# Three kinds of start in one kernel: products side by side on three banks, a tile loaded in the stage before, and first loads in another order

### What does this kernel compute?

```
qkv = x @ Wqkv;  q: 32 heads x 32,  k, v: 32 each
scores = q k^T / sqrt(32) + slope_h * (pos_k - pos_q), causal
a = softmax(scores) v                     (heads side by side: 1024)
y = layernorm(x + a @ Wo)
w_q = quantize_dequantize(weight)         (groups of 128, scale = absmax / 7)
out = layernorm(y + y @ w_q^T + bias)
```

### What does the change do?

**Projection.** Three banks hold products instead of four. Ahead of the loop stands `first_products`: products 0, 1 and 2 of chunk 0 run side by side, block by block of k, each on its bank, and wait only for the piece of `wq_lo` that they need. In chunk 0 DVE takes out products 0 to 2 first, and its quantizer's parts stand two products later. PE's and DVE's loops are edge loops (two turns written out at either end).

**Attention.** SP loads k and the first half of q, then distance, then the rest. The constants are issued by ACT. PE waits for the first four transfers only, then for the others where they are needed; DVE waits for distance. Turn 0 of step 0 stands behind piece 15 instead of behind all but the last few. The reciprocals of `early` are stored in the last step, and the loads of the last stage's first tile (`at_first`, `recip_first`) follow them there. The reciprocal of `late` and its store move to the last stage.

**Last stage.** `at_in` and `recip` have two buffers; loads run two tiles ahead. x of tile 0 and the loads of tile 1 come first, then ident, `ff_lo`, bias. DVE normalizes and splits tiles 0 and 1 ahead of the loop, then takes `late`'s reciprocal. SP's part is written out in full and waits for the sums of tile t - 1 before it loads x of tile t + 1.

```diff
-    mm_ring, tr_ring = Ring(MM, 4), Ring(TR, 4)
+    mm_ring, tr_ring = Ring(MM, 3), Ring(TR, 4)
...
+            def first_products():
+                for k in range(KT):
+                    pe.wait_ge(wq_lo_done, k + 1)
+                    for c in range(3):
+                        if k == 0:
+                            pe.wait_ge(mm_free, mm_ring.free(0, c))
...
+                        for n, (w, xt) in enumerate(((wq_hi, xt_hi), (wq_hi, xt_lo), (wq_lo, xt_hi))):
+                            last = nc.tensor.matmul(o, w[:, k, cols], xt[:, 0, k, :], start=(k == 0 and n == 0),
+                                                    stop=(k == KT - 1 and n == 2))
...
-            pe.wait_ge(wq_lo_done, KT)
             pe.wait_ge(tr_free, TR + KT)
+            first_products()
...
                 for c in range(MM):
-                    product(t, u, c)
-                    if c == 1:
+                    if not (first and c < 3):
+                        product(t, u, c)
+                    if c == (3 if first else 1):
...
-                    if c == 0:
+                    n = c - 2 if first else c
+                    if n == 0:
                         group_scales(t)
-                    if c <= 3:
-                        quotients(t, c // 2, c % 2 == 0)
-                    elif c == 4:
+                    if 0 <= n <= 3:
+                        quotients(t, n // 2, n % 2 == 0)
+                    elif n == 4:
                         fake_quantized(t)
...
-    first_maxima = [(0, x) for step in order for ahead, x in step if ahead] + [(0, ("turn", 1))]
+    half = BPH * HPG
+    first_maxima = [(0, ("piece", n)) for n in range(half)] + [(0, ("turn", 0))]
+    first_maxima += [(0, ("piece", n)) for n in range(half, len(pieces))] + [(0, ("turn", 1))]
...
-            pe.wait_ge(consts_in, 16 * 6)
-            pe.wait_ge(loaded[0], LOADS)
+            pe.wait_ge(first_in, 16 * (3 + 1))
             for w, item in first_maxima:
+                if item == ("turn", 0):
+                    pe.wait_ge(consts_in, 16 * 5)
+                if item == ("piece", half):
+                    pe.wait_ge(loaded[0], LOADS)
...
                 put_att(sp, t, 0)
+                if last:
+                    sp.wait_ge(recip_done, 1)
+                    sp.dma_start(early_d[1], early[:, :]).then_inc(recip_stored, 16)
+                    sp.wait_ge(recip_stored, 16)
+                    load_attended(sp, att_d, recip_d, at_first, recip_first, at_loaded[0], 0)
...
-            sp.dma_start(late[:, :], late_d[0]).then_inc(sums_back, 16)
-            sp.wait_ge(recip_done, 1)
-            sp.dma_start(early_d[1], early[:, :]).then_inc(recip_stored, 16)
-            sp.wait_ge(recip_done, 2)
-            sp.dma_start(late_d[1], late[:, :]).then_inc(recip_stored, 16)
-            sp.wait_ge(recip_stored, 32)
+            sp.dma_start(late[:, :], late_d).then_inc(late_in, 16)
...
+            normalize(0, 0, 0)
             split_lo(0, 0)
+            normalize(1, 1, 0)
+            split_lo(1, 1)
+            dve.wait_ge(late_in, 16)
+            nc.vector.reciprocal(late[:, :], late[:, :]).then_inc(late_done, 1)
...
                     sp.wait_ge(at_lo_done, t + 1)
-                    load(t + 1, 1 - u)
+                    if not first:
+                        sp.wait_ge(y_sum, t * HV)
+                    load_x(t + 1, 1 - u)
+                if not last and not before_last:
+                    load_at(t + 2, u)
```

More of the change, by code:

```diff
@@ L152, in layer @@
         w3_in = [ctx.enter_context(nc.semaphore(n)) for n in ("fo_hi_in", "fo_lo_in", "ff_hi_in")]
+        at_first = ctx.enter_context(nc.sbuf_tensor("at_first", [P, KT, P], fp32))
+        recip_first = ctx.enter_context(nc.sbuf_tensor("recip_first", [P, KT, P], fp32))
+        late = ctx.enter_context(nc.sbuf_tensor("late", [P, P], fp32))
+        at_loaded = [ctx.enter_context(nc.semaphore(f"at_loaded{n}")) for n in range(2)]
+        late_in, recip_stored = (ctx.enter_context(nc.semaphore(n)) for n in ("late_in", "recip_stored"))
         attend(nc, distance, qrows, krows, ident_h, slope_h, q_hi_d, q_lo_d, k_d, v_d, att_d, sums_d, recip_d,
-               wo_d, wf_d, w3, w3_in)
-        finish(nc, x, bias, ident_h, att_d, recip_d, wf_d, w3, w3_in, out)
+               wo_d, wf_d, w3, w3_in, at_first, recip_first, at_loaded, late, late_in, recip_stored)
+        finish(nc, x, bias, ident_h, att_d, recip_d, wf_d, w3, w3_in, at_first, recip_first, at_loaded, late, late_in, recip_stored, out)
 def project(nc, x, wqkv, wo, wf, qscale_h, ident_h, q_hi_d, q_lo_d, k_d, v_d, wo_d, wf_d):
@@ L477, in body @@
             def body(t, u, i):
-                last = isinstance(t, int) and t == NCH - 1
+                first, last = isinstance(t, int) and t == 0, isinstance(t, int) and t == NCH - 1
                 dve.wait_ge(wo_hi_done, t + 1)
@@ L953, in _ @@
         def _(dve):
[L954 removed]
+            dve.wait_ge(distance_in, 16)
             def reduce_item(w, item):
@@ L1003, in _, with load_attended, finish @@
             evacuate(ITS - 1, 1)
-            dve.wait_ge(sums_back, 32)
-            nc.vector.reciprocal(late[:, :], late[:, :]).then_inc(recip_done, 1)
-def finish(nc, x, bias_h, ident_h, att_d, recip_d, wf_d, w3, w3_in, out):
+def load_attended(sp, att_d, recip_d, at_in, recip, loaded, t):
+    sp.dma_start(at_in[:, :, :], att_d[:, :, bass.ds(t * P, P)].rearrange("g p q -> p g q")).then_inc(loaded, 16)
+    b, at = t // (S // P), (t % (S // P)) * P
+    for h in range(HPG):
+        src = recip_d[bass.ds(b * NG, NG), h, bass.ds(at, P)]
+        sp.dma_start(recip[h * D:(h + 1) * D, :, :], src[None, :, :].to_broadcast([D, NG, P])).then_inc(loaded, 16)
+def finish(nc, x, bias_h, ident_h, att_d, recip_d, wf_d, w3, w3_in, at_first, recip_first, at_loaded, late, late_in, recip_stored, out):
     NT = T // P
@@ L1121, in body @@
                 product(o_ps, o_done, at, (wo_hi, wo_lo), 0)
+                if isinstance(t, int) and t == 1:
+                    pe.wait_ge(ident_in, 16)
                 if not first:
@@ L1186, in _, with normalize @@
         def _(dve):
-            def normalize(t):
-                dve.wait_ge(at_loaded, (t + 1) * 16 * (1 + HPG))
-                nc.vector.tensor_tensor(at_in[:, :, :], at_in[:, :, :], recip[:, :, :], ALU.mult).then_inc(at_norm, 1)
+            def normalize(t, u, i):
+                dve.wait_ge(at_loaded[u], i * (16 * (1 + HPG)) + 16 * (1 + HPG))
+                nc.vector.tensor_tensor(at_in[u][:, :, :], at_in[u][:, :, :], recip[u][:, :, :], ALU.mult).then_inc(at_norm, 1)
             def split_lo(t, u):
                 dve.wait_ge(at_hi_done, t + 1)
-                nc.vector.tensor_tensor(at_lo[:, u, :, :], at_in[:, :, :], raw(at_hi[:, u, :, :]),
+                nc.vector.tensor_tensor(at_lo[:, u, :, :], at_in[u][:, :, :], raw(at_hi[:, u, :, :]),
                                         ALU.subtract).then_inc(at_lo_done, 1)
@@ L1259, in body @@
                 sum_and_stats(t, u, 0, 0)
-                if not last:
-                    normalize(t + 1)
+                if not first and not last:
+                    normalize(t + 1, 1 - u, i + u)
                 if not first:
```

103 lines of the change are left out of this document (58 added, 45 removed).

### Where does the old version spend its time?

How to read it: one execution, slowest core, us unless ns; L and a number is a source line. 1 busy time by engine, 2 the same in 40 slices (tenths; PEclk the granted TensorE clock), 3 DMA queues, 4 the chain that set the end, 5 groups by cost and what they waited for, 6 DMA issues and landing times. The chain is left out here.

```text
span 2376.7 us, 37626 instructions
## 1 busy us (share of the span) xinstructions
PE 2262.6 (95%) x12600; PEld 1535.1 (65%) x12600; DVE 1607.4 (68%) x4666; ACT 996.7 (42%) x1944; POOL 906.8 (38%) x558
## 2 busy tenths in 40 slices
PE   5999999959999999999999999994999999999998
PEld 4777777735555555555555555534888888888886
DVE  5777777657778777878778787742555565565654
ACT  3222222136777777777777777770011011010110
POOL 0000000006777787877777787770101101011010
PEclk8999999959999999999999999997999999999999
DMA  5554545356323333233332333225323323333230
GB/s 211 167 172 163 172 163 177 133 127 211 91 67 76 91 86 85 64 85 91 87 74 69 91 86 91 53 101 171 104 83 96 97 80 106 83 94 98 84 101 27
DMA packets 176808, 255.85 MB, mean 108 GB/s; under 512 B 15118, under 2 KB 104846, under 8 KB 176162
## 3 DMA queue, kind: packets, MB, share of 16 engines
q1 hardware_dynamic: 176674, 254.18, 37.2%
HBM read 166.04 MB, written 87.03 MB: 106 GB/s over the span
## 5 line engine op out<-in xcount | busy, mean ns | idle before, releaser
L966 DVE CUSTOM_DVE_ANT_0 unused<-pa,distance 128x512 bf16<-128x512 f32 (+3 forms) x1536 | 772.6, 554 | 242.4 <-PE pa L811 238.9
L944 ACT ACTIVATE probs<-pa,slope 128x512 f32<-128x512 f32 (+3 forms) x1536 | 765.8, 592 | 261.4 <-PE pa L834 122.3
L789 POOL TENSOR_TENSOR probs<-probs 128x1024 f32<-128x1024 f32 x252 | 673.2, 2671 | 89.3 <-ACT probs L944 63.0
L811 PE MATMUL pa<-k,ff_hi 96*128 96x512 f32 (+1 forms) x1008 | 319.6, 375 | 26.0 <-DMA slope<-in_c_slope 24.8
L1178 POOL TENSOR_TENSOR yb<-y,bias 128x1024 f32<-128x1024 f32 x32 | 77.4, 2420 | 667.7 <-DVE z L1201 631.2
L848 PE MATMUL pa<-probs,v 128*32 128x512 f32 (+3 forms) x3072 | 300.4, 493 | 2.3 <-issue 2.0
L834 PE MATMUL pa<-ff_hi,k 116*128 116x512 f32 (+1 forms) x798 | 300.0, 415 | 0.1
L811 PEld LDWEIGHTS pa<-k,ff_hi 96*128 96x128 f32 x1008 | 186.4, 194 | 145.1 <-DVE mx L966 84.8
L295 PE MATMUL ps<-xt_hi,wq_hi 128*128 128x512 f32 (+1 forms) x576 | 229.7, 399 | 26.9 <-DVE wq_lo L392 15.7
L1088 PE MATMUL pf<-fo_hi,at_hi 128*128 128x512 f32 x512 | 203.7, 398 | 32.4 <-DVE at_lo L1193 32.4
L775 POOL TENSOR_SCALAR_AFFINE_SELECT probs<-probs 128x512 f32<-128x512 f32 x256 | 158.6, 637 | 194.4 <-ACT probs L944 194.4
(11 more groups left out here) (110 smaller groups left out, 2986.1 us busy)
## 6 DMA issues: line engine op xcount, KB each, us to landing
ff_hi<-q_hi_d SPq DMA_DIRECT2D x84, 256.0 KB, 4.8
x_in<-in_L_attn_hidden_states SPq DMA_DIRECT2D x8, 2048.0 KB, 8.7
q_hi_d<-q_hi SPq DMA_DIRECT2D x64, 256.0 KB, 2.0
q_lo_d<-q_lo SPq DMA_DIRECT2D x64, 256.0 KB, 2.3
att_d<-att SPq DMA_DIRECT2D x64, 256.0 KB
at_in<-att_d SPq DMA_DIRECT2D x32, 512.0 KB, 4.3
recip<-recip_d SPq DMA_DIRECT2D x128, 128.0 KB, 5.6
x_in<-in_L_attn_hidden_states SPq DMA_DIRECT2D x32, 512.0 KB, 7.9
```

Of the source, the lines that this page charges most:

```text
L789: nc.gpsimd.tensor_tensor(o, o, probs[:, source % PR, h0:h1, 0:N], ALU.add).then_inc(add_done, 1)
L811: nc.tensor.matmul(bank[:, 0:keys], q3[u][0:3 * D, qb // BPH, h, qb % BPH * P:(qb % BPH + 1) * P], k3[u][0:3 * D, k0:k0 + keys], start=Tru ...
L944: nc.scalar.activation(probs[:, n % PR, h, 0:N], sc_ps[sc_ring.bank[use]][:, at:at + N], ACT.Exp, scale=slope[:, bass.ds(g * HPG + h, 1)]) ...
L966: nc.vector.tensor_tensor_reduce(out=unused[:, use % MXB, 0:keys], in0=bank[:, 0:keys], in1=distance[:, d0:d0 + keys], scale=1.0, scalar=- ...
```

### How fast was the old version?

| | us |
|---|---|
| three runs | 2375.4, 2377.4, 2378.5 (median 2377.37) |
| the profiled execution | 2378.41 |
| its span | 2376.7 |
| TensorE busy | 2262.6 (95%) |
| projection | 0 to 484.9 |
| attention | 484.9 to 1609.3 |
| last stage | 1609.3 to 2376.7 |

### What was predicted before the run?

TensorE was taken as fully busy within stages, with time to win only where stages begin and at the chunks' ends. Terms 11.4 + 5.5 + 17 = 34 us off the median 2377.4 gave 2343.5 us, range 2334 to 2354.

### What happened to the run time?

| | before | after |
|---|---|---|
| median of four runs, us | 2377.8 (2375.4 to 2378.5) | 2347.8 (2347.6 to 2351.2) |
| the profiled execution's span | 2376.7 | 2345.9 |
| attention's first issue | 484.9 | 470.1 |
| last stage's first issue | 1609.3 | 1590.5 |

A forecast was written before the change was run, and what follows sets the result against it.

The forecast's parts named there:

- (c): Projection chunks: weights' block lands some 4 us later, three banks bind, TensorE waits 1.6 us in seven chunks; 2354, chance 0.10.
- (e): Projection chunks: quantizer starts so late that product 4 waits more than 4.9 us for bank 1; above 2382, chance 0.02.
- (g): Projection, first chunk: turning three banks with every third matmul keeps it at 1.2 GHz; about 2360, chance 0.01.
- (a): Attention's last stores aren't held up by the first tile's loads; last stage starts 3.4 us earlier; 2340, chance 0.15.
- (b): Projection start: the first products' overlap is kept because DVE finds the time; 9 us more, 2335, chance 0.08.
- (f): Last stage: first tile isn't in at its start, TensorE starts only some 3 us earlier; 2354, chance 0.02.
- (d): Last stage: small loads of tiles 1 and 2 take 5 us longer in new company; 2348.5, chance 0.12.
- The ring's term: Projection, chunks' ends: with three banks all seven waits for q_lo go, 11.1 us, at cost 0.
- The start's term: Projection start: 12 of the 15.7 us wait filled, but lost to bank 0 and DVE's last quantizing step; 0.3 left.
- the price of ACT's constants: Attention's start: ACT's 480 KB beside the awaited loads cost 2.1 us, at the worst 4; the start gains 5.5.
- Only 0.95 us before the old 1609.35: Last stage starts at 1608.4, only 0.95 us earlier, as attention's last stores queue behind the first tile's loads.
- 17: Last stage, up to the first product with ff_hi: 18 us gained, or 16.4 with a low start; bounds 12 and 21.

The follow-up runs named there:

- ring3_only: The kernel before with three banks for the products instead of four; 2364.3 us, ratio 0.9942.
- before_wo_split: The kernel before with the load of fo_lo (4 MB) issued in attention's step 1 instead of step 0; 2375.5 us, ratio 0.9986.
- after_again: The kernel after once more, unchanged; 2348.0 us (2344.8 to 2350.4).
- consts_late: The kernel after, but ACT issues attention's 480 KB of constants only when distance has landed; 2349.5 us, ratio 0.9884.
- wf_store_early: The kernel after, but in the projection's last chunk SP issues W_f's last block before waiting for the last q product; 2345.4 us, ratio 0.9862.
- stores_first: The kernel after, but SP issues the loads of the last stage's first tile behind attention's last stores; 2348.0 us, ratio 0.9871.
- consts_on_sp: The kernel after, but SP issues attention's constants, ident behind distance, the others behind q's second half; turn 0 waits for ident alone; 2344.4 us, ratio 0.9857.
- best1: The kernel after with five edits: quantizer's parts earlier, W_f's last block stored earlier, constants from SP, fo_lo in step 1, turned_lo ahead of normalize; 2328.4 us, ratio 0.9782.

### Why was the prediction right where it was, and where not?

**Right:** the direction, the range, and the chain of each start. The products side by side (19.4 to 37.4), the lead that is lost to bank 0 and to DVE's last step, the ring without new waits, turn 0's bubble (DVE's first reduction to the first score 26.5 us, before 25.9), the last stage's first product 4.3 us into it (forecast 3.9) and the second tile 15.5 us behind it (forecast 15), the idle time and low start ahead of ff_hi. Rivals (c) and (e) are refuted by ring3_only, (g) by the granted clock of 1.00 from 24 to 37 us, (a), (b) and (f) by the traces. The total was closer than its parts: terms that were 3.4 and 2.6 us too small and 4.0 and 2.9 too large made up for each other, and that is luck. The time of rival (d), 2348.5, is the one measured, but not for its reason: tile 1's loads were in 13.4 us after the stage's first issue, where I had 12.7, and tile 2's 32.7, where I had 31.5.

**Projection, 3.4 us too little.** The ring's term was mis-sized: 12.4 to 12.7, not 11.1, because I priced a wait at its idle time alone. The start's term too: 2.3 to 2.4, not 0.3. Two steps failed there. "Whose load lands at 38.47 as before": Wo's block was in 1.2 us earlier. And DVE's chain from k_lo to its last quantizing step took 36.9 us, not 38.1. So it ended 2.5 us earlier, at 77.06, and the transposes came before 78, which the prediction had named as the sign that DVE's chain was wrong. The low clock took 1.6 us, about as assumed. The second step can be relied on: the chain took 36.8 to 37.2 us wherever its order was this one. The first can't: over thirteen traces, before and after, Wo's block lands anywhere between 36.4 and 38.4 us, and TensorE's wait for k_lo in the nine with `first_products` on three banks is between 2.1 and 4.9 us.

**Attention's start, 4 us too much.** The step that failed is the price of ACT's constants: 2.1 us, "at the worst the 4 us that they took at the end". They cost 5.5 to 5.8, measured by taking them away in two ways. The bound failed with it: I had taken it from a stretch in which these transfers ran behind the others in one queue, not beside them. Without them DVE starts after 9.1 to 9.4 us, where my sum gives 8.1. The cost is well above the bytes' share, since 480 KB at 225 GB/s would be 2.1 us.

The Trainium skill, "DMA: Bandwidth & Descriptors", section "Issuing engines are not separate DMA queues", says that such transfers interleave; the traces agree in this, as ACT's delayed SP's by 5.5 to 5.8 us.

**Inside attention, 2.6 us that I did not have.** I had read the waits by their releaser and passed over "issue" at L848, 2.0 us. It was SP's queue: row maxima behind 8 MB of weights. before_wo_split shows it; that the change moved this load and TensorE's clock kept its level there was no part of my argument.

**The last stage.** "Only 0.95 us before the old 1609.35" was 0: the stores took 5.3 us behind the tile's pieces and not 4.5. The shift up to the first ff_hi product was 15.8 and not 17: I had priced tile 2's loads by ff_lo's issue alone, and the chain has them behind late's reciprocal and SP's own issue (no run tests this). Behind it I had "17", between 18 with the clock kept and 16.4 without; the low stretch cost 2.6 us, not 1.6 (1.5 in after_again), and the tail 1.3 us more than before (its 48 matmuls 13.8 us, not 12.55; they follow 4.8 us of idle time in both kernels). In the three kernels after with the clock kept at ff_hi the piece is 716.9 to 717.6 us, 0.5 to 1.3 above the kernel before. Why such a stretch is shorter in one trace than in another wasn't settled.

### What carries over to other kernels?

A transfer that is moved to another engine's queue isn't out of the way: it now runs beside what one waits for, and here it cost more than twice its bytes. Put it behind the awaited ones in the same queue, and let each consumer wait for its own part alone, or the wait moves to the last of them (consts_late). Where a start is made earlier, look at what stands in program order between the awaited result and its consumer on the engine that delivers it; two such places in DVE's program were worth 2.4 and 6.7 us here. And a short stall in front of TensorE costs more than its length: 0.2 us in the seven waits of the ring, 1.5 to 2.6 where the clock fell with it.

### What did the runs show of the hardware?

- The granted clock after the same idle time differs from run to run: after 3.56 us it fell in one execution of the same projection and held in another, and after 3.55 us it had fallen as well. After 2.0 us (attention, kernel before) and 2.4 us (wf_store_early) it fell, after 2.1 us (stores_first) and 2.7 us (consts_late, second tile of the last stage) it held. A low start cost 1.5 to 2.6 us (17.97 and 19.11 us for the same 72 matmuls and not 16.35); the 1.5 to 1.7 of the earlier trace rows is the cheap end.
- With ACT's 20-row transfers beside SP's the DMA engines, all busy, moved 152 to 183 GB/s between 10 and 14 us after attention's first issue; without them 222 to 300 between 7 and 11 us. With the same transfers in SP's own queue it was 178 to 185 between 12 and 16 us in consts_on_sp, and 201 to 218 in the kernel before.
- Small transfers behind a large load in one queue wait for it: the row maxima of 8 KB landed 4.7 us after the end of their issue behind 8 MB of weights, and 1.3 us where 4 MB had been issued, which were in some 7 us before.
- The executions of one kernel scatter by up to 7 us (2321.9 to 2328.8 for best1), and the traces put up to 3 us of this at the projection's end: differences of 2 us between medians of four runs can't be trusted, those between the pieces of two traces can, when the cause stands at the place.
